# Gate projection as 512-column products over both sequences, with every engine's call list and the bank plan reordered

### Which function is being tuned?

```python
# x: (16, 256, 256); each core has 2 sequences of 256 tokens, D = 256
x = x + 0.5 * ffn(layernorm(x))          # two experts (gelu / relu), 512 hidden each, argmax gate
x = x + mixer(layernorm(x))
x = x + 0.5 * ffn(layernorm(x))          # the same weights again

def mixer(h):
    zxbcdt = h @ W_in                     # 256 -> 1064
    gate, xBC, dt = zxbcdt[..., :512], zxbcdt[..., 512:1056], zxbcdt[..., 1056:]
    xBC = silu(causal_conv4(xBC) + conv_b)
    x, B, C = xBC[..., :512], xBC[..., 512:528], xBC[..., 528:]     # 8 heads of 64, state 16
    dt = softplus(dt + dt_bias);  dA = exp(-exp(A_log) * dt)
    h_t = h_{t-1} * dA_t + (dt_t * x_t) B_t;   y_t = h_t . C_t      # 256 steps
    y = (y + D_skip * x) * silu(gate)
    y = y * rsqrt(mean(y * y) + 1e-5) * norm_w
    return y @ W_out                      # 512 -> 256
```

### Which lines change?

The gate projection was one product per sequence, feature tile and part, 256 token columns wide: 8 products of 6 matmuls. It becomes one product per feature tile for both sequences, 512 columns wide: 4 products of 6 matmuls, whose moving operand takes its two halves of 256 columns from the two sequences. For that the high and low transposed activations of both sequences lie in one tensor. Each gate product waits for both sequences' normalised, transposed and split input. ScalarE's gate activations stay four of 512 columns, now one for each feature tile. `dt_rows` gets a place of its own and no longer shares one with the gate. The banks are dealt anew, and the call lists of TensorE, ScalarE, VectorE and GpSimd are put in another order. In the new plan the third first product of the first layer is the first fill of its bank.

```diff
 PSUM_FILLS = [
-    [("T", 0), ("L1", 0, 1), ("L1", 0, 3), ("BC", 0), ("X", 0, 1), ("PX", 0, 0), ("HP", 0), ("G", 1, 0), ("G", 1, 1),
...
-    [("L1", 0, 0), ("L1", 0, 2), ("L1", 1, 0), ("L2", 0, 1, 1), ("L1", 1, 2), ("DT", 0), ("L2", 1, 0, 1),
...
+    [("L1", 0, 0), ("WG",), ("L1", 1, 0), ("BC", 0), ("SB", 0), ("DEC", 0, 1, 1), ("Y", 0, 0), ("MS", 0, 0),
+     ("DEC", 1, 1, 0)],
+    [("L1", 0, 2), ("L2", 0, 1, 0), ("L2", 0, 1, 1), ("L1", 1, 3), ("DEC", 0, 0, 1), ("G", 3), ("G", 2), ("CPT", 1),
+     ("L1", 3, 3), ("L2", 3, 1, 1)],
...
-        xt = [[sb(f"xt{s}_{part}", KD * SEQ, F32R)[:, :].rearrange("p (k n) -> p k n", k=KD) for part in ("hi", "lo")]
-              for s in range(NSEQ)]
+        xt_both = sb("xt_parts", NSEQ * 2 * KD * SEQ, F32R)[:, :].rearrange("p (s a k n) -> p s a k n", s=NSEQ, a=2, k=KD)
+        xt = [[xt_both[:, s, a] for a in range(2)] for s in range(NSEQ)]
...
-        dt_rows = gs[1][:, 0, :]
+        dt_rows = sb("dt_rows", SEQ)
...
+        def pe_gate(pe, q):
+
+            dst, done = fill(pe, "G", q)
+            pe.wait_ge(wi_split[1], 4 + q // 2)
+            for s in range(NSEQ):
+                xt_hi_there(pe, NSEQ + s)
+                emptied(pe, "T", NSEQ + s)
+            ins = product(pe, dst[:, :], lambda a, k: wi2[a][:, W_G + q, k, :], lambda a, k: xt_both[:, :, a, k, :],
+                          range(KD))
             ins.then_inc(done, 1)
...
-        def act_gate(a, s, pair):
-            src, done = filled(a, "G", s, pair)
-            a.activation(gs[s][:, 2 * pair:2 * pair + 2, :].rearrange("p q n -> p (q n)"), src[:, :],
-                         ACT.Silu).then_inc(done, 1)
+        def act_gate(a, q):
+            src, done = filled(a, "G", q)
+            a.activation(gs_both[:, :, q, :], src[:, :].rearrange("p (s n) -> p s n", s=NSEQ), ACT.Silu).then_inc(done, 1)
...
             pe_first(pe, 0, 0)
             pe_first(pe, 0, 1)
+            pe_gate_rows(pe)
             pe_first(pe, 0, 2)
-            pe_gate_rows(pe)
             pe_turn(pe, 1)
             pe_first(pe, 0, 3)
...
-            pe_pair(pe, 0, 'G', 0)
-            pe_bc(pe, 0)
-            pe_turn(pe, 3)
-            pe_pair(pe, 0, 'G', 1)
+            pe_turn(pe, 3)
...
             pe_bcdt(pe, 1)
-            pe_pair(pe, 1, 'X', 0)
+            pe_pair(pe, 1, 0)
+            pe_gate(pe, 3)
+            pe_gate(pe, 1)
+            pe_dt(pe, 1)
             pe_px(pe, 0, 0)
-            pe_dt(pe, 1)
-            pe_cpt(pe, 0)
-            pe_decay(pe, 0, 1, 1)
+            pe_gate(pe, 2)
+            pe_state(pe, 0)
             pe_px(pe, 0, 1)
-            pe_state(pe, 0)
             pe_y(pe, 0, 0)
-            pe_pair(pe, 1, 'X', 1)
-            pe_pair(pe, 1, 'G', 0)
+            pe_gate(pe, 0)
             pe_y(pe, 0, 1)
+            pe_pair(pe, 1, 1)
+            pe_bc(pe, 1)
...
-            pe_pair(pe, 1, 'G', 1)
-            pe_bc(pe, 1)
...
         def _(a):
-            act_warm(a)
-            act_ident4(a)
             act_wa_hi(a, 0)
             act_xt_hi(a, 0)
+            act_ident4(a)
             act_wa_hi(a, 1)
+            act_hidden(a, 0, 0)
             act_wa_hi(a, 2)
-            act_hidden(a, 0, 0)
             act_wa_hi(a, 3)
...
             dve_wa_lo(v, 1)
             dve_stats(v, 1, 0)
+            dve_gate_row(v)
             dve_stats(v, 1, 1)
             dve_moments(v, 1)
+            dve_veps(v, 1)
             dve_wa_lo(v, 2)
-            dve_veps(v, 1)
-            dve_gate_row(v)
+            dve_wa_lo(v, 3)
             dve_normed(v, 1)
```

More of the change, by code:

```diff
@@ L160, in macaron @@
         gs = [feature_major(staged, (NSEQ + s) * n_f) for s in range(NSEQ)]
+        gs_both = staged[:, NSEQ * n_f:2 * NSEQ * n_f].rearrange("p (s q n) -> p s q n", s=NSEQ, q=NQ)
         xd = [feature_major(stage_io, s * n_f) for s in range(NSEQ)]
         xn = [sb(f"xn{s}", TPS * D)[:, :].rearrange("p (t d) -> p t d", d=D) for s in range(NSEQ)]
-        xt = [[sb(f"xt{s}_{part}", KD * SEQ, F32R)[:, :].rearrange("p (k n) -> p k n", k=KD) for part in ("hi", "lo")]
-              for s in range(NSEQ)]
+        xt_both = sb("xt_parts", NSEQ * 2 * KD * SEQ, F32R)[:, :].rearrange("p (s a k n) -> p s a k n", s=NSEQ, a=2, k=KD)
+        xt = [[xt_both[:, s, a] for a in range(2)] for s in range(NSEQ)]
         NORMS = 3 * NSEQ
@@ L588, in pe_bcdt, with pe_pair @@
             pe_project(pe, s, dst[:, 0:SEQ], W_BC).then_inc(done, 1)
[L590 to L593, removed]
+        def pe_pair(pe, s, pair):
+            dst, done = fill(pe, "X", s, pair)
+            pe.wait_ge(wi_split[1], 2 + pair)
             for m in range(2):
-                ins = pe_project(pe, s, dst[:, m * SEQ:(m + 1) * SEQ], first + m)
+                ins = pe_project(pe, s, dst[:, m * SEQ:(m + 1) * SEQ], W_X + 2 * pair + m)
+            ins.then_inc(done, 1)
+        def pe_gate(pe, q):
[6 more added lines that the diff above has]
+                          range(KD))
             ins.then_inc(done, 1)
@@ L926, in dve_gated @@
             y4 = yg[c][:, :].rearrange("p (q t) -> p q t", q=NQ)
-            emptied(v, "G", s, 0)
-            emptied(v, "G", s, 1)
+            for q in range(NQ):
+                emptied(v, "G", q)
             emptied(v, "Y", s, c)
@@ L1054, in _ @@
             pe_first(pe, 0, 1)
+            pe_gate_rows(pe)
             pe_first(pe, 0, 2)
-            pe_gate_rows(pe)
             pe_turn(pe, 1)
             pe_first(pe, 0, 3)
+            pe_first(pe, 1, 0)
             pe_first(pe, 1, 1)
-            pe_first(pe, 1, 0)
-            pe_second(pe, 0, 0, 0)
             pe_second(pe, 0, 1, 0)
             pe_second(pe, 0, 1, 1)
+            pe_second(pe, 0, 0, 0)
+            pe_second(pe, 0, 0, 2)
             pe_second(pe, 0, 0, 1)
-            pe_second(pe, 0, 0, 2)
             pe_second(pe, 0, 0, 3)
@@ L1068, in _ @@
             pe_second(pe, 0, 1, 3)
+            pe_second(pe, 1, 1, 0)
+            pe_first(pe, 1, 2)
             pe_first(pe, 1, 3)
-            pe_first(pe, 1, 2)
             pe_turn(pe, 2)
             pe_second(pe, 1, 0, 0)
-            pe_second(pe, 1, 1, 0)
+            pe_second(pe, 1, 0, 1)
             pe_bcdt(pe, 0)
@@ L1076, in _ @@
             pe_dt(pe, 0)
-            pe_pair(pe, 0, 'X', 0)
+            pe_pair(pe, 0, 0)
             pe_second(pe, 1, 0, 2)
-            pe_second(pe, 1, 0, 1)
-            pe_pair(pe, 0, 'X', 1)
+            pe_second(pe, 1, 0, 3)
             pe_second(pe, 1, 1, 2)
-            pe_second(pe, 1, 0, 3)
             pe_second(pe, 1, 1, 3)
+            pe_pair(pe, 0, 1)
             pe_sums(pe, 0)
-            pe_decay(pe, 0, 1, 0)
-            pe_decay(pe, 0, 0, 0)
-            pe_decay(pe, 0, 0, 1)
@@ L1088, in _ @@
-            pe_pair(pe, 0, 'G', 0)
-            pe_bc(pe, 0)
-            pe_turn(pe, 3)
-            pe_pair(pe, 0, 'G', 1)
+            pe_bc(pe, 0)
+            pe_decay(pe, 0, 0, 1)
+            pe_decay(pe, 0, 0, 0)
+            pe_decay(pe, 0, 1, 1)
+            pe_turn(pe, 3)
+            pe_decay(pe, 0, 1, 0)
+            pe_cpt(pe, 0)
             pe_bcdt(pe, 1)
-            pe_pair(pe, 1, 'X', 0)
+            pe_pair(pe, 1, 0)
+            pe_gate(pe, 3)
+            pe_gate(pe, 1)
+            pe_dt(pe, 1)
@@ L1094, in _ @@
             pe_px(pe, 0, 0)
-            pe_dt(pe, 1)
-            pe_cpt(pe, 0)
-            pe_decay(pe, 0, 1, 1)
+            pe_gate(pe, 2)
+            pe_state(pe, 0)
             pe_px(pe, 0, 1)
-            pe_state(pe, 0)
             pe_y(pe, 0, 0)
-            pe_pair(pe, 1, 'X', 1)
-            pe_pair(pe, 1, 'G', 0)
+            pe_gate(pe, 0)
             pe_y(pe, 0, 1)
+            pe_pair(pe, 1, 1)
+            pe_bc(pe, 1)
             pe_ms(pe, 0, 0)
             pe_out(pe, 0, 0)
+            pe_ms(pe, 0, 1)
@@ L1106, in _ @@
             pe_out(pe, 0, 1)
-            pe_ms(pe, 0, 1)
-            pe_pair(pe, 1, 'G', 1)
-            pe_bc(pe, 1)
+            pe_sums(pe, 1)
+            pe_decay(pe, 1, 0, 1)
+            pe_decay(pe, 1, 1, 0)
             pe_decay(pe, 1, 1, 1)
             pe_decay(pe, 1, 0, 0)
-            pe_sums(pe, 1)
-            pe_decay(pe, 1, 0, 1)
+            pe_cpt(pe, 1)
             pe_turn(pe, 4)
             pe_px(pe, 1, 0)
-            pe_decay(pe, 1, 1, 0)
             pe_px(pe, 1, 1)
+            pe_first(pe, 2, 2)
@@ L1118, in _ @@
+            pe_state(pe, 1)
             pe_first(pe, 2, 0)
+            pe_first(pe, 2, 3)
+            pe_y(pe, 1, 0)
             pe_first(pe, 2, 1)
[L1120 to L1124, removed]
             pe_y(pe, 1, 1)
+            pe_second(pe, 2, 1, 0)
             pe_out(pe, 1, 0)
@@ L1129, in _ @@
             pe_ms(pe, 1, 1)
-            pe_second(pe, 2, 1, 0)
+            pe_second(pe, 2, 0, 0)
+            pe_second(pe, 2, 1, 2)
             pe_second(pe, 2, 0, 2)
+            pe_second(pe, 2, 0, 1)
             pe_second(pe, 2, 1, 1)
-            pe_second(pe, 2, 1, 2)
+            pe_turn(pe, 5)
```

(223 more changed lines are left out.)

### What did one profiled run look like?

How to read it: one execution, slowest core, us unless ns; L and a number is a source line. 1 busy time by engine, 2 the same in 40 slices (tenths; PEclk the granted TensorE clock), 3 DMA queues, 4 the chain that set the end, 5 groups by cost and what they waited for, 6 DMA issues and landing times.

```text
span 100.1 us, 2183 instructions; the slowest of 8 cores (99.0 to 100.1 us)
## 1 busy us (share of the span) xinstructions
PE 95.2 (95%) x764; PEld 86.5 (86%) x764; DVE 74.9 (75%) x202; ACT 64.7 (65%) x128; POOL 38.5 (39%) x53
## 2 busy tenths in 40 slices
PE   5999799999999999999999999999999999999990
PEld 3769689999999999999796889898968999999980
DVE  0468499468693999999998999999966557167831
ACT  6142899969457948979859798799874002278300
POOL 7120200645519054899964352684042430000000
PEclk9999999999999999999999999999999999999999
DMA  1989999400000000000000000000000000001111
GB/s 45 198 249 307 297 287 278 168 0 0 3 0 7 3 0 0 0 0 7 0 0 0 0 10 0 0 0 3 7 0 0 0 0 0 7 0 52 52 42 63
DMA packets 2720, 5.21 MB, mean 52 GB/s; under 512 B 275, under 2 KB 1427, under 8 KB 2710
## 3 DMA queue, kind: packets, MB, share of 16 engines
q1 hardware_dynamic: 2710, 5.08, 17.5%
HBM read 4.56 MB, written 0.52 MB: 51 GB/s over the span
## 4 chain that ended last, share of the span: by engine, by line
PE 86%; DMA 8%; SPq 2%; issue 1%; ACT 1%; DVE 0%
PE bank L268 56%; DMA stage_ab<-in_wa 8%; PE bank L959 7%; PE bank L909 4%; PE bank L799 4%; PE bank L442 3%; PE bank L544 2%; PE bank L836 2%; PE bank L905 2%; PE bank L784 1%; SPq L992 1%; SPq L988 1%; PE bank L951 1%; ACT hidf L512 1%; PE bank L870 1%
## 5 line engine op out<-in xcount | busy, mean ns | idle before, releaser
L268 PE MATMUL bank<-wb_hi,hid_hi 128*128 128x256 f32 x64 | 18.1, 282 | 0.0
L268 PE MATMUL bank<-wb_lo,hid_hi 128*128 128x256 f32 x64 | 17.9, 280 | 0.0
L268 PE MATMUL bank<-wb_hi,hid_lo 128*128 128x256 f32 x64 | 17.9, 280 | 0.0
L512 ACT ACTIVATE hidf<-bank,stage_ab 128x256 f32<-128x256 f32 x32 | 13.2, 468 | 4.1 <-PE bank L268 2.8
L268 PE MATMUL bank<-xt_hi,wa_hi 128*128 128x256 f32 x64 | 13.3, 289 | 0.7 <-ACT hidf L512 0.7
L629 DVE SCALAR_TENSOR_TENSOR acc<-bank,stage_ab,acc 128x255 f32<-128x255 f32 (+5 forms) x30 | 13.8, 472 | 0.1
L268 PE MATMUL bank<-xt_lo,wa_hi 128*128 128x256 f32 x64 | 12.8, 281 | 0.0
L268 PE MATMUL bank<-xt_hi,wa_lo 128*128 128x256 f32 x64 | 12.7, 279 | 0.0
L525 DVE TENSOR_TENSOR hid_lo<-hidf,hid_hi 128x512 fp32r<-128x512 f32 x14 | 9.6, 686 | 3.5 <-ACT hid_hi L519 3.5
L268 PEld LDWEIGHTS bank<-wb_lo,hid_hi 128*128 128x128 f32 x64 | 12.1, 188 | 0.0
L268 PEld LDWEIGHTS bank<-wb_hi,hid_hi 128*128 128x128 f32 x64 | 12.0, 188 | 0.0
(11 more groups left out here) (131 smaller groups left out, 220.0 us busy)
## 6 DMA issues: line engine op xcount, KB each, us to landing
stage_ab<-in_wb SPq DMA_DIRECT2D x2, 512.0 KB, 7.9
stage_ab<-in_wa SPq DMA_DIRECT2D x3, 256.0 KB, 7.6
stage_io<-in_win SPq DMA_DIRECT2D x1, 640.0 KB, 9.9
X<-in_x SPq DMA_DIRECT2D x2, 256.0 KB, 4.5
stage_io<-in_win SPq DMA_DIRECT2D x2, 256.0 KB, 10.7
stage_io<-in_wout SPq DMA_DIRECT2D x1, 512.0 KB, 11.3
out<-X SPq DMA_DIRECT2D x4, 128.0 KB, 1.7
stage_ab<-in_wa SPq DMA_DIRECT2D x1, 284.5 KB, 4.1
```

Of the source, the lines that this page charges most:

```text
L268: ins = pe.matmul(dst, lhs(a, k), rhs(b, k), start=begin and n == 0, stop=end and n == len(passes) - 1)
L512: ins = a.activation(hidf[n % 2][:, m, :], src[:, m * SEQ:(m + 1) * SEQ], func, bias=prm[:, Q_B0 + 2 * p + m:Q_B0 + 2 * p + m + 1])
```

### What were the times without the change?

| | before |
|---|---|
| time, median of 3 runs | 101.7 us (101.59 to 106.55) |
| span of the profiled execution, slowest core | 100.1 us (cores 99.0 to 100.1) |
| granted TensorE clock, all cores | 0.997 to 1.000 |
| TensorE matmul busy | 95.2 us, 95%, 764 instructions |
| TensorE weight load busy | 86.5 us, 86% |
| VectorE busy | 74.9 us, 75% |
| ScalarE busy | 64.7 us, 65% |
| GpSimd busy | 38.5 us, 39% |

### What was predicted before the run?

The prediction took TensorE to bound the kernel and summed 101.7 - 0.36 (gate) - 0.15 (start) = 101.2 us, range 100.2 to 102.3, with 0.89 for a time within 2%.

### Faster or slower?

Slower: a run takes 10.2% more time than it did.

| | before | changed |
|---|---|---|
| time, median | 101.78 us | 112.42 us (112.32 to 112.53, 4 runs) |
| ratio to the kernel before | | 1.102, 95% interval 1.096 to 1.108 |
| span of the profiled execution, slowest core | 100.1 us | 110.6 us |
| TensorE busy, instructions | 95.2 us, 764 | 98.4 us, 740 |
| VectorE busy | 74.9 us | 85.8 us |

The account below looks back on a forecast made before the run.

Parts of the forecast that it names:

- What bounds the kernel: Whole kernel: TensorE bounds it, holding 86% of the chain of waits, with hardly a gap once the first weights are in.
- The gate product: Gate projection: 48 float32r matmuls of 256 columns become 24 of 512, saving 0.36 us, 0.1 to 0.6 at the outside.
- The start: Kernel start: a fresh bank removes TensorE's 0.73 us wait, but the routing row now goes ahead; 0.15 us gained.
- the routing row: Start, now ahead of the fresh-bank product: weights there by 10 us gain up to 0.9 us; landing at 11.6 loses 0.4.
- I count nothing for the rest of the order.: Rest of the new order: counted as 0, though VectorE is busy 5.96 of 6.00 us in the middle.
- The strongest way to the other side: Before the second sequence's decays: bunched gates leave TensorE without filler, waiting some 2.5 us for full VectorE; 104.0 us.

### Why was the prediction wrong: what the new order does to VectorE was counted as nothing?

**The cause.** The changed call lists put certain VectorE instructions (those with two inputs in SBUF, and tensor_scalar from SBUF to SBUF) at moments when GpSimd is at work, and each then stands still until GpSimd's instruction ends; that a shared memory port is the reason is what the Trainium skill states, below. With GpSimd's large operations cut to a few columns and everything else of the changed kernel kept, it took 102.84 us instead of 112.42, and the kernel before treated likewise 101.59 instead of 101.78. The reverse holds too: moving one 1.90 us GpSimd instruction, in the otherwise untouched kernel before (101.79 us), to where VectorE's normalisation runs made that 0.74 us pair last 2.29 us, TensorE wait 1.56 us and the kernel take 103.52 us.

**How the collisions look.** VectorE's excess in the changed kernel's trace, each time under a GpSimd instruction with tensors in SBUF: clipping 1.26 and 1.12 us for instructions of 0.17 us; a routing product 1.52 for 0.42; the normalisation of the third layer norm 3.24 for 0.74; steps of the time-step series 1.27, 0.94, 1.25 and 1.23 for about 0.16 each. That is 1.09 + 0.95 + 1.10 + 2.50 + 1.11 + 0.78 + 1.09 + 1.07 = 9.7 of the 10.9 us by which VectorE's busy time grew. In the kernel before none of these met GpSimd for more than 0.2 us, and none was long. Not every VectorE instruction is stopped. Two convolution taps, which read PSUM, took 0.86 us together under GpSimd's decay matrix at 50.4 to 51.7 us, no more than elsewhere (0.47 us each). Nor were those stopped that read one SBUF tensor in another form than tensor_scalar: a reciprocal took 0.25 us at 40.82 us under GpSimd's weight split, as in the kernel before without one, and two statistics of the layer norm 0.74 us in the kernel before, under a GpSimd split at 38.87 to 40.17 us.

The Trainium skill, "SBUF — State Buffer", § Who interferes with whom, gives the reason: VectorE's second port pair is GpSimd's only one; a VectorE instruction with two SBUF inputs contends with a GpSimd one that reads SBUF, and so does one in a 2-port mode, which tensor_scalar can enter; there whoever comes second "fully blocks". The traces agree: tensor_scalar instructions from SBUF to SBUF (3.24 us for the pair) and products with two SBUF inputs (1.52 us) were stopped, and none that read PSUM.

**From VectorE to the end.** TensorE was the bound and had no slack, so VectorE's delays reached it where it next needed VectorE. The transposes that open each layer norm's work started, on the slowest core before and after: the second at 14.0 and 13.9 us, the third at 27.9 and 32.5, the fourth at 42.6 and 49.2, the fifth at 63.1 and 73.8, the sixth at 83.4 and 94.0. The loss builds up between 14 and 74 us, where the long VectorE instructions are, and doesn't grow behind that. The difference at a single place also holds some work that the new order moved across it. On half of the cores the waits from 31 to 34 us were followed by the lower clock level (a granted clock of 0.50, 1.2 GHz) until about 37 us, which makes 0.83 on average from 30 to 40 us. Those cores ended about 1.3 us later than the others.

**The steps of the prediction.**

- *What bounds the kernel: TensorE, without a gap.* Right for the kernel before. It was also the reason why nothing could absorb a delay.
- *The gate product: 0.36 us less by 24 wide matmuls (0.1 to 0.6), from the ratio of plain float32 ones.* Mis-sized within its bounds. In the changed kernel a 512-column matmul steps on by 0.23 us (52.84, 53.30 and 53.53 us are the starts of one, the third and the fourth), and two of 256 columns step by 0.236, which makes 24 x 0.006 = 0.15 us. With the gates narrow again in place the kernel took 112.53 us instead of 112.42: no difference to be seen.
- *The start: 0.15 us gained, mostly a wait of TensorE of 0.73 us for a late bank that would go.* Not borne out. On the slowest cores the first bias row of the second products, after the same 72 first-product matmuls, went at 18.56 us, before at 18.70. But the 0.73 us stood only on that one core; on the other seven of the kernel before the same wait was 0.20 us or less. The median of the eight cores for that bias row is 18.53 us, before 18.05: about 0.5 us lost in the one execution of each that was traced, of which a later landing of the input makes 0.2. Of the routing row the step had the risk right: VectorE waited 0.42 us for the weights, which landed at 10.6 us. A load of ScalarE's activation table of 1.28 us, now at 9.16 us and on the chain of waits, was not foreseen; the kernel before has only one at 0.79 us there.
- *"I count nothing for the rest of the order."* This is the step that failed, by 10 us. I had looked at how full VectorE was, 5.96 of 6.00 us, and taken the durations of its instructions as fixed. They depend on what GpSimd does at the time. The kernel before shows no long VectorE instruction, as its lists keep such meetings short; that is a property of that order, not of the instructions. GpSimd's scaling and VectorE's clipping stood in the diff with new neighbours, and I didn't lay the two timelines side by side.
- *The strongest way to the other side: bunched gates leave TensorE without filler, 2.5 us of waiting for a full VectorE, 104.0 us.* The engine waited for was the right one, the reason wasn't. No wait of TensorE for VectorE between the fourth transposes and the second sequence's decays was over 0.55 us, and with the same bunched gates but short GpSimd operations the kernel took 102.84 us.

One sign of it did stand in the trace of the kernel before, in the stretch whose busy times were read: a decay matrix of GpSimd that started under one of VectorE's took 1.57 us, and the next one, with no such neighbour, 1.30.

```profile
46.66 0.67 DVE L826 TENSOR_TENSOR M<-decay,sbct 128x512 f32<-128x512 f32 x1
...
46.89 1.57 POOL L826 TENSOR_TENSOR M<-decay,sbct 128x512 f32<-128x512 f32 x1
...
50.27 1.30 POOL L826 TENSOR_TENSOR M<-decay,sbct 128x512 f32<-128x512 f32 x1
```

**Moving the victim gives back only a part.** With the clipping, whose excess was 2.0 us, put back to the start, the changed kernel took 112.09 us, 0.3 us less, and about 1 us less on cores of like clock: the two hidden-layer splits behind it moved under the same GpSimd instructions and took 3.20 us instead of 1.28, but TensorE had to wait only for the first of them (0.28 us instead of 1.57, and 0.3 us more at its next wait). With GpSimd's scaling put back instead, the kernel took 109.85 us: 2.6 us came back, since nothing else of GpSimd stood over the normalisation then.

**What stays open.** The 1.25 us between the two kernels with short GpSimd operations. In the changed one's trace are a wait of 0.62 us of the fifth transposes for VectorE's normalisation and one of 0.23 us for ScalarE; the rest wasn't traced to a cause, and neither was the later start. GpSimd's results came sooner with its operations short, so that this pair of runs doesn't split the 9.6 us into VectorE's standstills alone. Whether a VectorE and a GpSimd list could be found for the new banks that avoid the meetings with all the work kept wasn't tried.

### What carries over to other kernels?

Before reordering VectorE or GpSimd, lay their two timelines side by side: a VectorE instruction with two inputs in SBUF, or a tensor_scalar from SBUF to SBUF, can last until the GpSimd instruction that it meets is over, whatever its own size (1.26 us for 8 columns here), while one that reads PSUM doesn't. An unchanged instruction count with a grown busy time is the sign of it in a page. In a kernel whose bound has no slack, a GpSimd instruction moved into "idle" time can cost nearly its whole length (1.7 us for one of 1.90). Here moving the GpSimd instruction away gave back 2.6 us; moving VectorE's instruction away gave back about 1 us of an excess of 2.0, as the next one took its place.

### What did the runs show of the hardware beyond what was expected?

- A VectorE tensor_scalar on 8 columns took 1.26 us under a GpSimd instruction and 0.16 us between two.
- The blocking works in the other direction too: GpSimd's two weight splits, 2.65 us in the changed kernel, took 3.12 us where VectorE's two hidden-layer splits ran among them, and its two decay matrices at 57.15 us took 3.04 us with one of VectorE's between them, where one alone took 1.28.
- A VectorE reciprocal and the layer norm's statistics, which read one SBUF tensor, weren't slowed under a GpSimd instruction (0.25 us, and 0.74 for two).
- A float32r matmul of 512 columns stepped on by 0.23 us and two of 256 by 0.236: width beyond 256 columns bought next to nothing here.
